# Polynomial sine on VectorE, moved waits, GpSimd rotating three quarters of the queries, and first maxima two heads at a time

## The chip, the cores and the metric

The kernel runs on the 8 cores of one Trainium2 chip. Each core takes 128 of the 4 x 256 = 1024 tokens and holds all the weights, and no core talks to another. The metric is the device time of the slowest core, in microseconds (us). Below, PE is TensorE, DVE is VectorE, ACT is ScalarE, POOL is GpSimd and SP is SyncE, which issues nearly all DMAs.

## The reference

```
x = x + teacher attention(layernorm(x), ctx)        # 1: softmax of (ctx Wq + bq)(ctx Wk + bk)^T, 256 x 256, applied to x
x = x + MoE0(layernorm(x))                          # 2: 8 experts of 176, top 2, SiLU, and a shared expert of 352
x = x + cross attention(layernorm(x), ctx, pos)     # 3: 32 heads of width 8, axial RoPE on queries and keys, bias bout
x = x + MoE1(layernorm(x))                          # 4: 8 experts of 128, top 2, exact GELU, shared expert of 256, biases
```

RoPE needs the sine and cosine of `pos * freq` for the queries' own tokens and for the two tiles of 128 context tokens. The kernel holds them as the sines of 3 x 8 angles in each partition, `trig`, where a cosine is the sine of an angle with pi/2 added.

## The kernel before

**Layout.** Tokens lie on the 128 partitions. A product that needs more precision than fp16 is made of three fp16 products: a tile has a high part (its fp16 rounding, `_h`) and a low part (what the rounding left, `_l`). Weights arrive in fp32 and are split on the core: the high part by ACT or POOL, the low part by POOL or DVE.

**Order.** The program of each engine is written out by hand, in order, with semaphores between engines. An engine waits at the first wait that isn't met, whatever stands behind it. `link` makes an operation of DVE or POOL wait for the one before it. `stirred(k, n)` issues n matmuls of 512 columns on a constant tile, whose results nobody reads. The only work of SP after the loads is twelve small DMAs that spread the turned keys into `kz`, and the store of the output.

**Stage 1 (0 to 13 us).** PE forms Q0 and K0. DVE adds their biases (L1061, L1065), takes row maxima, ACT the exponentials. `xa` is x after the first attention (L1088), `xn["b"]` its centred rows (L1092). DVE also brings the 24 angles into a range of one turn (L1053 to L1059), and ACT takes their sine (L800) with a table of its own, ahead of the table for the exponential (L801).

**Stage 2 (13 to 36 us).** Five slabs of hidden units. For each slab s: `hidden0(s)` on PE, `half0(s)` on ACT (a tanh), `gated(s)` and the weighting L1118 on DVE, `turn0(s)` on PE, `take0(s)` on ACT, `down0` on PE. PE's order is hidden0(0), context keys and values, hidden0(1), turn0(0), hidden0(2), turn0(1), down0(0), hidden0(3), turn0(2) and so on. Beside it ACT makes the high parts of the slabs (L786) and POOL the low parts (L385), except for two pieces that DVE makes at L1008, one behind slab 0 and one behind slab 1. Then POOL rotates the keys of both context tiles with `trig` (`rotate`, L286 to L298), and PE turns them round (`keys_turn`). `xb` is the result (L1125).

**Stage 3 (36 to 69 us).** DVE makes the centred `xn["q"]` (L1131) and a root by three Newton steps (L1136, L1137). The 32 heads form 8 groups of 4. The queries come in three pieces: groups 0 and 1, groups 2 and 3, groups 4 to 7. DVE rotates the first two, POOL the last; PE turns each (`queries_turn`) and ACT copies it to `qT1`. For each group, `natural(g)` on PE forms the logits with queries on partitions, DVE takes the negated row maximum of each head (L1162, one operation for four heads), `max_turn(g)` turns queries and maxima together, ACT copies them to `qmT`, `logits(2g)` and `logits(2g+1)` form the logits again the other way round with the maximum subtracted, ACT takes the exponentials (L898), and `values(g)` sums the values. PE's loop runs g from 0 to 7 with `values` one group behind and `natural` three ahead. Behind its eight maxima DVE splits the last gate's weights into `gate_h` and `gate_l` (L1163, L1166: 16 columns each), makes `eps_c`, and only then copies the summed values of groups 0 to 3 out of PSUM (`take_values(0)`, L1147). PE turns these back in `back(0)`, which stands in its order ahead of the last four logits, followed by `attn_turn` and `project`; `xc` is the result (L1174). POOL meanwhile makes high (L399) and low (L404) parts of `w1` and `w2` in eight operations of 1280 columns each, one of them ahead of the rotation.

**Stage 4 (69 to 84.6 us).** Seven pieces of hidden units: `hidden1` on PE, `normed` on DVE, `gelu` on ACT, `weighted` on DVE, a split into high (ACT, for the last two DVE) and low (POOL, for the last two DVE), `down1` on PE.

## Time and profile before

| | |
|---|---|
| median of 3 runs | 86.15 us (85.08 to 86.19) |
| the profiled execution | 86.38 us; span of its slowest core, core 2: 84.6 us |
| spans of the eight cores | 77.5 to 84.6 us |
| busy on core 2 | PE 67.4 us (80%), DVE 57.2 (68%), POOL 51.8 (61%), ACT 43.3 (51%) |
| chain that ended last | PE 49%, DVE 28%, issue 8%, ACT 7%, DMA 4% |

The span runs from the first to the last instruction of a core, and the time has 1.8 us around it. The chain that ended last is followed back from the last instruction to whatever released each step. It changes engines all the way through, so that no one engine's busy time is the bound: what counts is who is late at each handover. The granted clock of TensorE is given as a share of 2.4 GHz; 0.50 is 1.2 GHz.

### The profile page before, as it was taken

The page shows a single profiled execution, that of the slowest core. Times are in us where ns is not written, and L with a number is a line of the kernel's source. Part 1 is how long each engine was busy: PE and PEld are TensorE (multiplying, and loading weights), DVE is VectorE, ACT ScalarE, POOL GpSimd, SP SyncE. Part 2 cuts the span into 40 slices and gives each one's busy share as a digit, 9 for nine tenths or more (in the row PEclk, how much of TensorE's full clock was granted, in tenths as well). Part 3 has the DMA queues.
Part 4 walks back from the last instruction along what each step waited for, and adds up shares of the span by engine and source line. Part 5 has one row for each costly group of instructions (what it writes and reads, how often), then busy time and mean ns, then how long its engine had stood idle before and what let it go on. Part 6 is the DMA issues. An engine that isn't in the chain of part 4 may idle for free.

```text
span 84.6 us, 1584 instructions; the slowest of 8 cores (77.5 to 84.6 us)
## 1 busy us (share of the span) xinstructions
PE 67.4 (80%) x542; PEld 43.9 (52%) x542; DVE 57.2 (68%) x178; ACT 43.3 (51%) x107; POOL 51.8 (61%) x62
## 2 busy tenths in 40 slices
PE   3996794999959999987286999994059988899770
PEld 1254351586627798854023676662055642798450
DVE  4498899888396522278998558889950527895760
ACT  4226891997942524194105657885005366197700
POOL 7428199999599994082899999999900000021800
PEclk9999999999999999999965579999655799999999
DMA  1979999999989888733231000000000000000001
GB/s 16 306 174 259 299 313 323 321 311 359 295 256 237 191 198 231 253 132 91 58 96 32 0 8 0 0 0 8 0 0 0 0 0 0 8 4 0 0 0 62
DMA packets 5706, 10.23 MB, mean 121 GB/s; under 512 B 601, under 2 KB 4290, under 8 KB 5698
## 3 DMA queue, kind: packets, MB, share of 16 engines
q1 hardware_dynamic: 5554, 10.09, 42.4%
q8 instruction: 4, 0.07, 0.3%
q10 hardware_dynamic: 144, 0.04, 0.3%
q14 instruction: 4, 0.03, 0.1%
HBM read 9.47 MB, written 0.13 MB: 114 GB/s over the span
## 4 chain that ended last, share of the span: by engine, by line
PE 49%; DVE 28%; issue 8%; ACT 7%; DMA 4%; POOL 1%; DVEq 0%
PE bank L505 8%; PE bank L533 7%; PE bank L646 5%; PE bank L630 5%; PE bank L608 5%; DMA tok_s<-in_tok 4%; DVE qa L1162 3%; PE bank L658 3%; DVE gate_h L1163 2%; DVE newton_q L1136 2%; PE bank L274 2%; PE bank L276 2%; PE bank L275 2%; PE bank L520 2%; PE bank L668 2%
## 5 line engine op out<-in xcount | busy, mean ns | idle before, releaser
L898 ACT ACTIVATE hid_h<-bank 128x512 f32<-128x512 f32 x16 | 9.6, 606 | 8.1 <-PE bank L630 8.1
L423 POOL TENSOR_TENSOR hid_l<-hid_l 128x256 f16<-128x256 f32 (+1 forms) x5 | 2.9, 581 | 16.2 <-ACT hid_l L937 16.2
L1162 DVE TENSOR_REDUCE qa<-bank 128x4 f16<-128x1024 f32 x8 | 9.7, 1227 | 3.2 <-PE bank L608 3.2
L399 POOL TENSOR_TENSOR w_h<-w_s,zero 128x1280 f16<-128x1280 f32 x4 | 9.4, 2353 | 3.4 <-DMA w_s<-in_w 3.4
L432 PE MATMUL bank<-stir 128*128 128x512 f16 x30 | 9.6, 429 | 1.3 <-POOL stir L364 1.3
L404 POOL TENSOR_TENSOR w_l<-w_s,w_h 128x1280 f16<-128x1280 f32 x4 | 10.4, 2610 | 0.2
L385 POOL TENSOR_TENSOR hid_l<-hid_s,hid_h 128x768 f16<-128x768 f32 (+1 forms) x6 | 9.2, 1554 | 1.3 <-ACT hid_h L786 1.3
L630 PEld LDWEIGHTS bank<-qmT,kz 128*128 128x128 f16 x64 | 5.6, 117 | 2.6 <-issue 1.0
L630 PE MATMUL bank<-qmT,kz 128*128 128x128 f16 x64 | 6.8, 255 | 0.1
L533 PE MATMUL bank<-down_s,act0T 128*128 128x256 f32 (+1 forms) x28 | 6.7, 379 | 0.0
L608 PE MATMUL bank<-kz,qT 128*128 128x512 f16 x16 | 6.2, 488 | 0.2 <-ACT qT L888 0.2
L646 PE MATMUL bank<-hid_h,va 128*32 128x128 f32 x128 | 6.1, 316 | 0.0
L786 ACT CAST hid_h<-hid_s 128x768 f16<-128x768 f32 (+1 forms) x8 | 6.0, 776 | 0.0
L658 PE MATMUL bank<-tok_s,hid_h 128*128 128x128 f32 x8 | 2.4, 396 | 4.1 <-DVE hid_h L1147 4.1
L533 PEld LDWEIGHTS bank<-down_s,act0T 128*128 128x128 f32 (+1 forms) x28 | 5.0, 190 | 0.5
L432 PEld LDWEIGHTS bank<-stir 128*128 128x128 f16 x30 | 3.1, 106 | 3.9 <-POOL stir L364 1.3
L380 POOL TENSOR_TENSOR hid_l<-hid_s,hid_h 128x384 f16<-128x384 f32 x4 | 3.6, 912 | 2.2 <-ACT hid_h L794 2.2
L836 ACT ACTIVATE half<-bank,half_factor 128x384 f32<-128x384 f32 (+1 forms) x5 | 2.8, 560 | 3.8 <-PE bank L505 3.7
L505 PE MATMUL bank<-hid_h,xnT_h_b 128*128 128x384 f16 (+1 forms) x20 | 4.6, 312 | 0.1
L1014 DVE SCALAR_TENSOR_TENSOR both<-half,bank 128x384 f32<-128x384 f32 (+1 forms) x5 | 2.6, 516 | 3.1 <-ACT half L836 3.1
L505 PE MATMUL bank<-hid_h,xnT_l_b 128*128 128x384 f16 (+1 forms) x20 | 4.7, 314 | 0.0
L505 PE MATMUL bank<-hid_l,xnT_h_b 128*128 128x384 f16 (+1 forms) x20 | 4.6, 312 | 0.0
(238 smaller groups left out, 173.1 us busy)
## 6 DMA issues: line engine op xcount, KB each, us to landing
hid_s<-in_hid SPq DMA_DIRECT2D x4, 768.0 KB, 10.3
w_s<-in_w SPq DMA_DIRECT2D x2, 1280.0 KB, 18.7
down_s<-in_down SPq DMA_DIRECT2D x1, 896.0 KB, 17.2
down_s<-in_down SPq DMA_DIRECT2D x1, 768.0 KB, 16.3
att_s<-in_att SPq DMA_DIRECT2D x1, 517.0 KB, 12.1
hid_s<-in_hid SPq DMA_DIRECT2D x1, 448.0 KB, 14.6
ctx_s<-in_ctx SPq DMA_DIRECT2D x1, 257.0 KB, 3.3
att_s<-in_att SPq DMA_DIRECT2D x1, 256.0 KB, 11.4
```

What stands on the lines that cost most here:

```text
L385: g.tensor_tensor(hid0_l[:, part], hid0_s[:, part], hid0_h[:, part], ALU.subtract).then_inc(hid0_low[s], 1)
L399: g.tensor_tensor(high, src, zero[:].to_broadcast(list(src.shape)), ALU.add).then_inc(w_high, 1)
L404: g.tensor_tensor(rest_of, src, high, ALU.subtract).then_inc(low, 1)
L432: mm(bank[:, k, 0:512], stir[:, 0:P], stir[:], start=True, stop=True)
L505: last = mm(place, rows["b"][:, c * P:(c + 1) * P], part, start=(kind == 0 and c == 0), stop=(kind == len(kinds) - 1 and c == DC - 1))
L533: last = mm(Y0, act0T[0:m, c], down0_s[0:m, c], start=(c == 0), stop=(c == NC0 - 1))
L608: last = mm(natural_place(g)[:, 2 * k:2 * k + 2], qT1[:, g], kz[:, 2 * k:2 * k + 2, g], start=True, stop=True)
L630: last = mm(logits_place(i)[:, j, t], kz[:, 2 * k + j, g, t * P:(t + 1) * P], qmT[:, g], start=True, stop=True)
L646: last = mm(place[r, at:at + P], va[:, t, HG * g + j], wT[:, (2 * g + j // 2) % WRING, j % 2, t], start=(t == 0), stop=(t == KT - 1))
L786: copy(hid0_h[:, piece0(s, k)], hid0_s[:, piece0(s, k)]).then_inc(hid0_high[s], 1)
L898: act(wT[:, i % WRING].rearrange("p j t q -> p (j t q)"), logits_place(i).rearrange("p j t q -> p (j t q)"), ACT.Exp, scale=SCALE).then_in ...
L1162: v.tensor_reduce(qa[:, HG * g:HG * (g + 1), MAXROW], natural_place(g), X, ALU.max, negate=True).then_inc(nmax_ready, 1)
```

## The change

- The sine leaves ACT, with its table load. DVE computes it from the reduced angles by a polynomial (`sines`, 13 linked operations with one operand in PSUM, 24 columns each), behind the weighting of slab 1. POOL's memsets no longer wait for the angles.
- Two operations go from DVE to ACT: the bias of K0, and `xn["b"]`.
- DVE's low part of slab 3 goes from behind slab 0 to behind slab 1. On ACT the high part `split0(1, 0)` goes behind `turn_high("b")`.
- POOL gets the split of the last gate's weights, and the rotation of the queries of groups 2 and 3. Its first operation on `w1` waits for `xn["q"]`. ACT copies both later pieces of the queries for it.
- DVE takes the first maxima in two operations of two heads. The first `max_turn` and the first `logits` need only two heads, and work on 64 rows. There are nine max turns.
- The turn of the last queries goes behind `natural(3)`, and DVE copies it, ahead of the maxima of group 3. `values(0)` and `natural(4)` wait for this.
- DVE makes the high part of the second half of `w2`, between `take_values(0)` and `take_values(1)`; POOL has one such operation fewer.
- `eps_c` is one operation. In stage 4 DVE makes the high parts of pieces 2, 3 and 6 and the low part of 6, ACT the high parts and POOL the low parts of the others; `weight_rows` comes one `hidden1` earlier, and the copy `combT` one `gelu` later.
- PE has one more stir ahead of the second norm's turn, two more ahead of the third's, one more ahead of the first queries' turn, and three new ones ahead of the first max turn.

```diff
@@ gpsimd
-            pool.wait_ge(ang_ready, 1)
...
             pool.wait_ge(zero_set, 1)
+            pool.wait_ge(tok_loaded, 16)
+            g.tensor_tensor(gate_h[:], gate_w[1], zero[:].unsqueeze(2).to_broadcast([P, DC, E]), ALU.add).then_inc(gate_split, 1)
+            pool.wait_ge(gate_split, 1)
+            g.tensor_tensor(gate_l[:], gate_w[1], gate_h[:], ALU.subtract).then_inc(gate_split, 1)
+            pool.wait_ge(xn_ready["q"], 1)
             high_part(0)
-            pool.wait_ge(q_ready, 1)
-            rotate(g, link, 0, q_s, None, trig[:, 0:HD], Q_HEADS[2], qa, 1, qa_ready[2])
+            for k in (1, 2):
+                pool.wait_ge(q_ready, k)
+                rotate(g, link, 0, later_queries(k), None, trig[:, 0:HD], Q_HEADS[k], qa, 1, qa_ready[k])
@@ tensor
             queries_turn(1)
+            stirred(6, 3)
             max_turn(0)
+            logits(0)
+            max_turn(1)
+            natural(2)
+            logits(1)
+            max_turn(2)
+            natural(3)
             queries_turn(2)
-            natural(2)
-            for g in range(G):
+            for g in range(1, G):
...
             hidden1(4)
+            weight_rows()
             hidden1(5)
-            weight_rows()
@@ scalar
-            act(spare[:, 1:2], spare[:, 0:1], ACT.Sin)
-            sc.wait_ge(ang_ready, 1)
-            act(trig[:], ang[:], ACT.Sin).then_inc(trig_ready, 1)
             act(spare[:, 2:3], spare[:, 0:1], ACT.Exp)
+            sc.wait_ge(qk0_psum, 2)
+            act(kT0[:], K0, ACT.Identity, bias=bk).then_inc(k0_ready, 1)
...
+            sc.wait_ge(less_b_ready, 1)
+            act(xn["b"][:], xa[:], ACT.Identity, scale=rstd["a"][:, 0:1], bias=less_b[:]).then_inc(xn_ready["b"], 1)
+
+            turn_high("b")
             split0(1, 0)
@@ vector
+            def sines():
+                link(v.tensor_scalar(TURNS, ang[:], 1.0 / (TWO_PI_HI + TWO_PI_LO), ROUND, ALU.mult, ALU.add))
+                link(v.tensor_scalar(TURNS, TURNS, -ROUND, None, ALU.add))
+                for part in (TWO_PI_HI, TWO_PI_LO):
+                    link(v.scalar_tensor_tensor(ang[:], TURNS, -part, ang[:], ALU.mult, ALU.add))
+                link(v.tensor_scalar(ANG, ang[:], 1.0, None, ALU.mult))
+                link(v.tensor_tensor(SQUARE, ANG, ang[:], ALU.mult))
+                link(v.tensor_scalar(series[:], SQUARE, SINE[-1], None, ALU.mult))
+                for term in reversed(SINE[1:-1]):
+                    link(v.scalar_tensor_tensor(series[:], series[:], term, SQUARE, ALU.add, ALU.mult))
+                v.scalar_tensor_tensor(trig[:], series[:], SINE[0], ANG, ALU.add, ALU.mult).then_inc(trig_ready, 1)
...
-                if s == 0:
+                if s == 1:
                     split0(3, 1)
-                if s == 1:
+                    sines()
                     split0(4, 1)
...
+                if g == 0:
+                    for k in range(2):
+                        v.tensor_reduce(qa[:, 2 * k:2 * k + 2, MAXROW], natural_place(0)[:, 2 * k:2 * k + 2], X, ALU.max, negate=True).then_inc(nmax_ready, 1)
+                    continue
+                if g == 3:
+                    groups, _, place = QUERIES[2]
+                    dve.wait_ge(qT1_psum, 3)
+                    v.tensor_copy(qT1[:, groups[0]:groups[-1] + 1].rearrange("p g q -> p (g q)"), place).then_inc(qT1_late, 1)
...
-            v.tensor_copy(gate_h[:], gate_w[1]).then_inc(gate_split, 1)
-            link(v.tensor_tensor(eps_c[:], rstd["q"][:], rstd["q"][:], ALU.mult))
-            dve.wait_ge(gate_split, 1)
-            v.tensor_tensor(gate_l[:], gate_w[1], gate_h[:], ALU.subtract).then_inc(gate_split, 1)
-            link(v.tensor_scalar(eps_c[:], eps_c[:], -0.5 * EPS, None, ALU.mult))
-            for piece in range(len(PIECES) - 1):
-                take_values(piece)
+            link(v.tensor_scalar(eps_c[:], rstd["q"][:], rstd["q"][:, 0:1], -0.5 * EPS, ALU.mult, ALU.mult))
+            take_values(0)
+            dve.wait_ge(w2_loaded, 16)
+            v.tensor_copy(w2_h[:, NC1 // 2:].rearrange("p c n -> p (c n)"),
+                          w2_s[:, NC1 // 2:].rearrange("p c n -> p (c n)")).then_inc(last_high, 1)
+            take_values(1)
```

## Rows read from the trace of the kernel before

**Rows 1.** Spans and granted clocks of two cores.
```profile
core 1: 77.5 us, clock 1.000
core 2: 84.6 us, clock 0.919
```

**Rows 2.** Chain that ended last, core 2: start us, us, what.
```profile
56.81 1.92 DVE gate_h L1163
...
61.51 0.70 DVE hid_h L1147
...
69.44 0.44 DVE xc L1174 x2
```

**Rows 3.** Timeline of POOL, core 2: start us, us, engine line op, tiles, [idle before].
```profile
36.17 2.47 POOL L399 TENSOR_TENSOR w_h<-w_s,zero 128x1280 f16<-128x1280 f32 x1 [3.38 <-DMA w_s<-in_w]
...
56.38 2.32 POOL L399 TENSOR_TENSOR w_h<-w_s,zero 128x1280 f16<-128x1280 f32 x1
58.78 2.60 POOL L404 TENSOR_TENSOR w_l<-w_s,w_h 128x1280 f16<-128x1280 f32 x1
```

**Rows 4.** Timeline of PE, core 2, stage 3.
```profile
41.75 0.28 PE L590 MATMUL bank<-ident,qa 128*128 128x128 f16 x2 [2.13 <-DVE qa L298]
...
50.10 0.60 PE L608 MATMUL bank<-kz,qT 128*128 128x512 f16 x2
...
62.26 0.69 PE L658 MATMUL bank<-tok_s,hid_h 128*128 128x128 f32 x2 [4.10 <-DVE hid_h L1147]
```

**Rows 5.** Two windows of core 2; the granted clock follows POOL's entry.
```profile
44.00:46.00 2.00, 1.25 (x9) 0.80 (x9) 2.00 (x2) 0.69 (x3) 2.00 (x1) 0.50 0.23 58
...
64.00:66.00 2.00, 2.00 (x30) 1.23 (x26) 0.49 (x2) 0.50 (x2) 0.00 (x0) 0.50 0.00 0
```

**Rows 6.** Chain that ended last, core 1, from the first query rotation.
```profile
38.85 0.08 DVE turn_cos L288
...
46.61 0.54 PE bank L608 x2
...
56.90 0.44 PE bank L658 x2
...
62.37 0.44 DVE xc L1174 x2
```

**Rows 7.** Timeline of PE, core 2, stage 1.
```profile
5.07 0.69 PE L458 MATMUL bank<-ctx_s 128*128 128x256 f32 x2
...
7.09 1.10 PE L463 MATMUL bank<-kT,qT 128*128 128x256 f32 x4 [0.89 <-DVE kT L1065]
```

**Rows 8.** Timeline of ACT, core 2: an operation on 256 columns with a pointer bias.
```profile
36.16 0.51 ACT L876 ACTIVATE hid_l<-xb,less_q 128x256 f32<-128x256 f32 x1
```

**Rows 9.** Timeline of DVE, core 2, stages 1 to 3.
```profile
5.08 0.40 DVE L1058 SCALAR_TENSOR_TENSOR ang<-turns,ang 128x24 f32<-128x24 f32 x2
...
13.13 0.99 DVE L1092 TENSOR_SCALAR xn_b<-xa,less_b,rstd_a 128x256 f32<-128x256 f32 x1
...
22.46 0.96 DVE L1008 TENSOR_TENSOR hid_l<-hid_s,hid_h 128x768 f16<-128x768 f32 x1 [1.49 <-ACT hid_h L786]
...
25.93 0.86 DVE L1118 SCALAR_TENSOR_TENSOR act<-both,comb,bank 128x112 f32<-128x112 f32 x3
...
37.35 1.30 DVE L1136 SCALAR_TENSOR_TENSOR newton_q<-rstd_q,nhalf_q 128x1 f32<-128x1 f32 x1
...
39.78 0.28 DVE L288 SCALAR_TENSOR_TENSOR turn_cos<-bank,rstd_q,trig 128x64 f32<-128x64 f32 x1
```

**Rows 10.** Timeline of POOL, core 2, stage 2.
```profile
15.79 6.46 POOL L385 TENSOR_TENSOR hid_l<-hid_s,hid_h 128x768 f16<-128x768 f32 x4 [0.17 <-ACT hid_h L786]
...
24.34 0.62 POOL L286 TENSOR_TENSOR turn_cos<-k_s,trig 128x256 f32<-128x256 f32 x1
...
32.11 0.67 POOL L298 TENSOR_TENSOR ka<-turned,ka 128x256 f16<-128x256 f32 x1
```

**Rows 11.** Timeline of PE, core 2, stage 2.
```profile
28.47 0.49 PE L520 MATMUL bank<-tok_s,act 128*128 128x128 f32 x3
```

**Rows 12.** Chain that ended last, core 2, stage 4.
```profile
79.07 0.68 POOL hid_l L423
79.80 0.28 PE bank L274
```

More of the change, by code:

```diff
@@ L138, in xattn_moe_kernel @@
         act0T = sb("act0T", P, NC0, P)
-        ang, turns, trig = (sb(n, P, 3 * HD) for n in ("ang", "turns", "trig"))
+        ang, series, trig = (sb(n, P, 3 * HD) for n in ("ang", "series", "trig"))
         k_s = sb("k_s", P, KT, D)
@@ L203, in xattn_moe_kernel @@
         qa_ready = [sem(f"qa_ready{k}") for k in range(3)]
+        qT1_late = sem("qT1_late")
         qmT_psum, qmT_ready, lgT_psum, w_ready = (sem(n) for n in ("qmT_psum", "qmT_ready", "lgT_psum", "w_ready"))
@@ L221, in xattn_moe_kernel @@
         GATE_F0 = bank[:, 4, 0:E]
+        TURNS, ANG, SQUARE = (bank[:, 7, (i + 1) * 32:(i + 1) * 32 + 3 * HD] for i in range(3))
         K1, V1 = (bank[:, k].rearrange("p (t d) -> p t d", t=KT) for k in (5, 6))
@@ L312, in first_piece, with later_queries @@
             return slice((2 * k + w) * n, (2 * k + w + 1) * n)
+        def later_queries(k):
+            heads, first = Q_HEADS[k], Q_HEADS[1].start
+            return q_s[:, HD * (heads.start - first):HD * (heads.stop - first)]
         block = ctx.enter_context(nc.Block())
@@ L571, in _ @@
                 keys_turn(part)
-            stirred(2, 1)
+            stirred(2, 3)
             turn("q")
@@ L595, in natural @@
                 for k, (groups, *_) in enumerate(QUERIES):
-                    if g == groups[0]:
+                    if g == groups[0] and k < 2:
                         pe.wait_ge(qT1_ready, k + 1)
+                    if g == groups[0] and k == 2:
+                        pe.wait_ge(qT1_late, 1)
                 if g == 0:
-                    pe.wait_ge(q_ready, 1)
+                    pe.wait_ge(q_ready, 2)
                 if g == 1:
@@ L609, in natural, with max_turn @@
                 last.then_inc(nat_psum, 1)
-            def max_turn(g):
-                pe.wait_ge(nmax_ready, g + 1)
-                if g == 0:
+            def max_turn(m):
+                g = max(m - 1, 0)
+                pe.wait_ge(nmax_ready, m + 1)
+                if m == 0:
                     pe.wait_ge(qT1_ready, 1)
-                if g >= 1:
-                    pe.wait_ge(qmT_ready, g)
-                tr(QM_T, qa[:, HG * g:HG * (g + 1)].rearrange("p h s -> p (h s)"), ident16[:]).then_inc(qmT_psum, 1)
+                if m >= 1:
+                    pe.wait_ge(qmT_ready, m)
+                heads = slice(0, HG // 2) if m == 0 else slice(HG * g, HG * (g + 1))
+                tr(QM_T[0:SLOT * (heads.stop - heads.start)], qa[:, heads].rearrange("p h s -> p (h s)"), ident16[:]).then_inc(qmT_psum, 1)
             def logits(i):
                 g, k = i // 2, i % 2
-                pe.wait_ge(qmT_ready, g + 1)
+                pe.wait_ge(qmT_ready, g + 2 if i else 1)
+                rows = qmT[:, g] if i else qmT_half[:]
+                deep = rows.shape[0]
                 if i == 1:
@@ L629, in logits @@
                     for t in range(KT):
-                        last = mm(logits_place(i)[:, j, t], kz[:, 2 * k + j, g, t * P:(t + 1) * P], qmT[:, g], start=True, stop=True)
+                        last = mm(logits_place(i)[:, j, t], kz[0:deep, 2 * k + j, g, t * P:(t + 1) * P], rows, start=True, stop=True)
                 last.then_inc(lgT_psum, 1)
@@ L882, in _ @@
             sc.wait_ge(q1_psum, len(QUERIES))
-            act(q_s, QUERIES[2][1], ACT.Identity, scale=rstd["q"][:, 0:1]).then_inc(q_ready, 1)
+            for k in (1, 2):
+                act(later_queries(k), QUERIES[k][1], ACT.Identity, scale=rstd["q"][:, 0:1]).then_inc(q_ready, 1)
             def take_queries(k):
@@ L945, in _ @@
             gelu(2)
+            gelu(3)
             sc.wait_ge(combT_psum, 1)
             nc.scalar.mul(combT[:], COMB_T, 0.5).then_inc(combT_ready, 1)
-            gelu(3)
-            high1(2)
             gelu(4)
-            high1(3)
             gelu(5)
+            gelu(6)
             high1(4)
-            gelu(6)
+            high1(5)
         @block.vector
@@ L1054, in _ @@
             link(v.tensor_tensor(ang[:], ang[:], phase, ALU.add))
-            link(v.tensor_scalar(turns[:], ang[:], 1.0 / (TWO_PI_HI + TWO_PI_LO), ROUND, ALU.mult, ALU.add))
-            link(v.tensor_scalar(turns[:], turns[:], -ROUND, None, ALU.add))
-            for part in (TWO_PI_HI, TWO_PI_LO):
-                link(v.scalar_tensor_tensor(ang[:], turns[:], -part, ang[:], ALU.mult, ALU.add))
-            v.tensor_scalar(ang[:], ang[:], PI_BELOW, -PI_BELOW, ALU.min, ALU.max).then_inc(ang_ready, 1)
             dve.wait_ge(qk0_psum, 1)
@@ L1139, in _ @@
             v.memset(spare_v[:], 0.0).then_inc(rstd_q_ready, 1)
-            for k in range(2):
-                dve.wait_ge(q1_psum, k + 1)
-                rotate(v, link, 0, QUERIES[k][1], rstd["q"][:, 0:1], trig[:, 0:HD], Q_HEADS[k], qa, 1, qa_ready[k])
+            dve.wait_ge(q1_psum, 1)
+            rotate(v, link, 0, QUERIES[0][1], rstd["q"][:, 0:1], trig[:, 0:HD], Q_HEADS[0], qa, 1, qa_ready[0])
             def take_values(piece):
```

102 lines of the change are left out of this document (56 added, 46 removed).

## The prediction

> **What bounds the kernel now.** I read the cores first. The slowest core, core 2, spans 84.6 us at a mean granted clock of 0.919, and core 1 spans 77.5 us at 1.000 [rows 1]. The work is the same, so the slowest core's stalls and lost clock are what to look for. Next comes the chain that ended last, where `gate_h`, a cast of 16 columns, takes 1.92 us, and `take_values(0)` starts only at 61.51 [rows 2]. POOL's timeline says why [rows 3]. Its operation on `w2` from 56.38 ends at 58.70, just where `gate_h` ends; the next one ends at 61.38, just ahead of `take_values(0)`. DVE isn't working there. It stands behind POOL, twice. PE pays: it is idle for 4.10 us ahead of `back(0)` [rows 4].
>
> The windows show the second price. The granted clock is 0.50, that is 1.2 GHz, in 64:66, after this idle time, and also in 44:46, after the 2.13 us in which PE waited for the first rotated queries [rows 4, 5]. On core 1, which lost no clock, `back(0)` to `xc` takes 62.37 - 56.90 = 5.47 us [rows 6]; on core 2 it takes 69.44 - 62.26 = 7.18 [rows 2, 4]. So 1.7 us of core 2's span are clock lost behind the stall. In the same way core 2 needs 50.10 - 39.78 = 10.3 us from the first rotation to `natural(4)` [rows 4, 9], and core 1 46.61 - 38.85 = 7.8 [rows 6].
>
> **The change part by part**, on core 2's profiled execution.
>
> *Stage 1.* K0 is complete at 5.07 + 0.69 = 5.76, and the energies start at 7.09, released by DVE's `kT` [rows 7]. On ACT the bias costs about 0.5 us (the nearest row has 0.51 [rows 8]) and no longer stands behind DVE's angles and statistics: energies at about 6.35, -0.74. The whole chain up to `xa` follows. `xn["b"]` took 0.99 us on DVE [rows 9]; ACT takes 0.5 to 0.6, with about 0.05 for the handover: -0.35. PE's second stage starts 1.1 us earlier. The bounds are 0.7 and 1.3.
>
> *Stage 2 gives this back.* DVE now does `split0(3, 1)`, 13 sine operations and `split0(4, 1)` between slabs 1 and 2. A linked operation on 24 columns takes 0.20 us, with the gap about 0.22 [rows 9], so the sines take 2.9 us. With the head start and nothing ahead of `gated(1)`, slab 1's weighting is done at about 21.6. `split0(3, 1)` has two SBUF inputs, like the operations that stalled above. POOL's low parts follow each other every 6.46 / 4 = 1.62 us [rows 10], the first of them now 0.7 us later since ACT makes its high part later; POOL is then at work until about 22.7, so the split runs 22.8 to 23.8 (0.96 [rows 9]). The sines end at 26.7, the other split at 27.3, `gated(2)` and the weighting (0.55 and 0.86 [rows 9]) at 28.7. PE takes these at 28.47 now [rows 11], and would be ready for them at 26.7. So it waits 2 us, and passes `turn0(2)` 0.3 us later than before. If POOL doesn't hold the split up, it is 0.9 earlier; if the operations on PSUM take 0.27 instead of 0.22, 0.9 later.
>
> The keys point the same way. POOL's rotation ran from 24.34 to 32.78 [rows 10], 8.4 us, of which some 0.4 were a collision with DVE. It now waits for the sines and the split: 27.3 to 35.4. PE wants the keys at about 35.6. What was a reserve of 2.5 us is used up. I take +0.3 for `xb`, between -0.9 and +1.0.
>
> *The third norm.* POOL's first operation on `w1` now starts after `xn["q"]`, at about 36.85 instead of 36.17, and lasts 2.3 to 2.5 us [rows 3]. DVE's first Newton step, which stood behind it for 1.30 us [rows 9], still does, and until 39.2. The first rotation starts at 40.35 against 39.78 [rows 9]: +0.27 besides the 0.3. The core where `w1` lands early never had this stall and gets it: up to 1.2 us on a core that isn't the slowest. Bounds 0 and +0.6. The added stirs fill waits of PE, as the first rotation is later than they end.
>
> *Start of the loop.* The first max turn no longer needs DVE's second rotation, and half a reduction is 0.7 us. But PE comes to it through `natural(1)`, `queries_turn(1)` and three stirs (0.65 us at full clock, 1.3 at half). POOL's rotation of 64 columns costs between 1.05 us (a quarter of the 4.2 us that each of the two key tiles of 256 took [rows 10]) and 4.2; I take 2.3, as eight operations have their fixed part, and it ends at about 43, in time. Then `values(0)` and `natural(4)` stand behind a DVE copy that itself waits for `queries_turn(2)`. Going through the order at half clock, `natural(4)` comes 10.9 us after the first rotation starts, where it was 10.3; at full clock 8.1 where it was 7.8. I take +0.6. The bounds are -1.3 (the second rotation's time wholly gained) and +1.2.
>
> *The stall.* With the gate split gone, `take_values(0)` follows the last maxima at once and is done before PE comes for it. -4.1, and the clock behind it -1.7 [rows 4 to 6]. If the clock still falls there, only -4.1.
>
> *What is late next.* DVE's cast of 1280 columns costs between 0.8 and 1.6 us: 768 columns with two inputs took 0.96 [rows 9], which is 1.6 for 1280; half of this is my lower end, an estimate, as it reads only one input. It must wait for the end of the POOL operation under way, up to 2.6 us [rows 3]. `take_values(1)` is wanted 2.4 us after `back(0)`. POOL's two rotations move its queue 2.4 us later. By that queue the cast becomes ready shortly ahead of a boundary on a core at full clock, and on a core that lost clock it waits till about 0.4 us after `back(0)` starts; both are in time, so 0. Missing the boundary costs 1.3 us.
>
> The SBUF — State Buffer page of the Trainium skill, section Who interferes with whom, says that casts in a two-port mode and DVE operations with two SBUF inputs exclude GpSimd's reads for a whole instruction, whoever comes first. It speaks against putting this cast on DVE. By it alone an arrival at random would wait 1.2 us and mostly be hidden. The trace agrees for the 16 columns that took 1.92 us [rows 2, 3].
>
> *Stage 4.* POOL's low part starts at 79.07 and PE goes on at 79.80 [rows 12]. With `weight_rows` earlier, two high parts on DVE and `combT` off the way of `gelu(3)`, these come about 0.9 us sooner, and PE's own order then binds. -0.7, between -0.2 and -1.0.
>
> **Sum:** 0.3 + 0.27 + 0.6 - 4.1 - 1.7 - 0.7 = -5.3 us. 86.38 - 5.3 = 81.1. The profiled execution was 0.2 us above the median of 86.15, so 80.9.
>
> **The rivals.**
>
> *No clock is lost.* The 2.8 us between 10.9 and 8.1 fall away on every core if PE's wait for the first queries, now about 2 us with the longer stirs, doesn't lower the clock. For it: core 1 kept 1.000. Against it: now all cores get the stall of the first Newton step, and one core of eight is enough. 80.9 - 2.8 = 78.1. Chance 0.23.
>
> *The cast is late, or another handover slips.* The cast arrives just behind a boundary of POOL's queue, +1.3, or a handover in stage 2 or in the first turns of the loop comes at the upper end of its bounds (+0.7 each) as well: 82.2 to 83.3. For it: the times at which DVE and POOL meet are known here to some 0.5 us only. Against it: a core that lost clock, as the slowest one did, comes to `back(1)` late enough to hide the wait. Chance 0.20.
>
> *Most is given back.* The new 2 us wait of PE ahead of `turn0(2)` lowers the clock for part of stage 2 (+1.7, what the later stall cost) and the cast is late as well: about 84.5, within 2% of before. Chance 0.10.
>
> *Slower.* The mechanism is the sines. They hold `turn0(2)`, the granted clock falls to 1.2 GHz there as it did after a wait of 2.13 us [rows 4, 5], and stays low for the rest of stage 2 and the keys' turn. That is 7.5 us of PE work that takes twice as long: 80.9 + 7.5 = 88.4. It decides from 5.3 us of such work on. For it speaks that DVE gets 2.9 us of new work in a stage where PE waits for DVE; against it, that core 2 lost only 2.5 us after its wait. Chance 0.05.
>
> *That the stall does not go* would need another operation of DVE ahead of `take_values(0)` that stands behind POOL. There is only `eps_c`, one column; others of one column stalled only where they read two tiles from SBUF, as the Newton step did, and this one reads `rstd` alone. I put it with the late handovers.
>
> **How the numbers follow.** The forecast, 80.9, has 0.42; its own range is 79.6 to 82.2. Faster by over 2% (below 84.4) holds the forecast, the first two rivals: 0.85. Within 2%, about what a measurement of this kernel can tell from no change: 0.10. Slower: 0.05. The range of 8 in 10 takes in all of the forecast's, the first rival down to a little below its value, and the second: 77.8 to 83.4.
>
> **What would show it.** PE's idle time ahead of L658 for `back(0)` under 0.5 us. A PE wait of about 2 us ahead of `turn0(2)`, released by DVE. The first Newton step at 1.3 us or more on all cores. The cast to `w2_h` longer than 1.6 us where it stands behind POOL. Low clock after 42 us on some cores and on none after `back(0)`. It would be wrong if `xb` came over 1 us later than before, if PE waited in the loop for `qT1_late` by more than 0.5 us per group, or if the low clock spread into stage 2.

## The result, and the profile after

The changed kernel takes 80.96 us (median of 4 runs, 80.56 to 81.37) where the kernel before took 85.8 us beside it (85.08 to 86.19). The ratio is 0.942, with an interval of 0.924 to 0.960. The forecast was 80.9. The profiled execution took 81.08 us, with a span of 79.3 us on its slowest core. In some executions the cores of one die run at a lower clock whatever the kernel; the ratios leave these out, the medians do not, and where an experiment below has no interval, too few others were left.

Spans and granted clocks of the cores after, to be read beside [rows 1]:

```profile
core 2: 78.1 us, clock 1.000
core 3: 76.3 us, clock 1.000
core 4: 79.3 us, clock 0.957
core 5: 76.2 us, clock 1.000
...
core 7: 75.8 us, clock 0.999
```

Now core 4 is the slowest, at 0.957 instead of core 2's 0.919. The chain that ended last, on core 4 (start us, us, what), answers to [rows 2]:

```profile
22.02 2.17 DVE hid_l L1042
...
37.78 1.53 DVE newton_q L1175
...
58.58 0.57 PE bank L672 x16
...
64.56 0.44 DVE xc L1219 x2
```

No DVE operation stands between the last `values` (L672) and `back(0)`. DVE's timeline on the same core (start us, us, engine, line, operation, tiles, idle before) shows why:

```profile
56.58 1.23 DVE L1208 TENSOR_REDUCE qa<-bank 128x4 f16<-128x1024 f32 x1 [0.39 <-PE bank L630]
57.72 0.20 DVE L1209 TENSOR_SCALAR eps_c<-rstd_q 128x1 f32<-128x1 f32 x1
57.96 0.69 DVE L1185 COPY hid_h<-bank 128x512 f32<-128x512 f32 x1
58.56 1.16 DVE L1212 CAST w_h<-w_s 128x1280 f16<-128x1280 f32 x1
```

Between the last maxima and `take_values(0)` there is only the new `eps_c`, 0.20 us, though POOL is inside an operation that began at 56.42 (the third of its rows below). DVE's cast starts at 58.56 and ends at about 59.7; POOL's last low part waits for it. POOL's timeline, core 4:

```profile
26.96 0.93 POOL L291 TENSOR_TENSOR turn_cos<-k_s,trig 128x256 f32<-128x256 f32 x1 [1.88 <-DVE trig L1091]
...
36.96 2.32 POOL L407 TENSOR_TENSOR w_h<-w_s,zero 128x1280 f16<-128x1280 f32 x1 [1.16 <-DVE xn_q L1170]
...
56.42 2.62 POOL L415 TENSOR_TENSOR w_l<-w_s,w_h 128x1280 f16<-128x1280 f32 x1
59.80 2.62 POOL L415 TENSOR_TENSOR w_l<-w_s,w_h 128x1280 f16<-128x1280 f32 x1 [0.76 <-DVE w_h L1212]
```

PE's timeline on core 4 answers to [rows 4] and [rows 11]. The wait of 4.10 us ahead of `back(0)` (L684, the last row) is gone. Two waits of 1.64 us are there, ahead of `turn0(2)` (L540), where there was none (one of 1.04 ahead of `turn0(1)` is gone), and ahead of the first queries (L610), where there were 2.13:

```profile
28.84 0.55 PE L540 MATMUL bank<-tok_s,act 128*128 128x128 f32 x3 [1.64 <-DVE act L1157]
...
42.11 0.28 PE L610 MATMUL bank<-ident,qa 128*128 128x128 f16 x2 [1.64 <-DVE qa L303]
...
59.09 0.44 PE L684 MATMUL bank<-tok_s,hid_h 128*128 128x128 f32 x2
```

The windows of core 4 answer to [rows 5]; the granted clock follows POOL's entry. It is 0.50, the level of 1.2 GHz, behind the second of these waits, and 1.00 behind `back(0)`:

```profile
44.00:46.00 2.00, 1.83 (x7) 0.52 (x5) 1.93 (x3) 0.51 (x2) 1.94 (x7) 0.50 0.28 68
...
62.00:64.00 2.00, 1.63 (x7) 0.90 (x7) 0.84 (x4) 0.83 (x4) 0.42 (x1) 1.00 0.00 0
```

The spans of the two slowest cores, 84.6 and 79.3, differ by 5.3 us. By stretches, core 2 before and core 4 after:

| stretch | before | after | difference | forecast |
|---|---|---|---|---|
| start to the first product on `ctx` | 4.06 | 4.32 | +0.26 | none, the loads' landing |
| from there to `xb` | 31.39 | 31.55 | +0.16 | +0.3 |
| `xb` to the first rotation | 4.33 | 4.56 | +0.23 | +0.27 |
| rotation to `natural(4)` | 10.32 | 10.66 | +0.34 | +0.6 |
| `natural(4)` to `back(0)` | 12.16 | 8.00 | -4.16 | -4.1 |
| `back(0)` to `xc` | 7.18 | 5.47 | -1.71 | -1.7 |
| `xc` to the last operation | 12.54 | 12.14 | -0.40 | -0.7 |

### The profile page after: what moved, and what is told of

Same layout as the page of the kernel before. It is cut to its first block, busy times and chain, and to the rows that moved or that the text cites. A ratio compares the mean times of both kernels' runs of the same rounds, so it can differ in the third digit from the quotient of the medians.

```text
span 79.3 us, 1615 instructions; the slowest of 8 cores (75.8 to 79.3 us)
## 1 busy us (share of the span) xinstructions
PE 67.5 (85%) x550; PEld 43.7 (55%) x550; DVE 53.1 (67%) x176; ACT 41.8 (53%) x106; POOL 52.7 (66%) x72
## 4 chain that ended last, share of the span: by engine, by line
PE 58%; DVE 24%; ACT 6%; DMA 4%; issue 4%; DVEq 0%
PE bank L630 6%; PE bank L656 6%; PE bank L553 6%; PE bank L672 6%; PE bank L525 5%; DMA ctx_s<-in_ctx 4%; DVE hid_l L1042 4%; PE bank L279 3%; PE bank L281 3%; PE bank L280 3%; DVE newton_q L1175 3%; DVE act L1157 2%; PE bank L684 2%; PE bank L452 2%; PE bank L694 2%
## 5 line engine op out<-in xcount | busy, mean ns | idle before, releaser
L452 PE MATMUL bank<-stir 128*128 128x512 f16 x37 | 11.9, 440 | 1.3 <-POOL stir L373 1.3
L1208 DVE TENSOR_REDUCE qa<-bank 128x4 f16<-128x1024 f32 x7 | 8.6, 1228 | 3.5 <-PE bank L630 3.5
L393 POOL TENSOR_TENSOR hid_l<-hid_s,hid_h 128x768 f16<-128x768 f32 (+1 forms) x6 | 9.8, 1671 | 1.5 <-ACT hid_h L815 1.5
L443 POOL TENSOR_TENSOR hid_l<-hid_l 128x128 f16<-128x128 f32 (+1 forms) x6 | 3.3, 561 | 9.7 <-ACT hid_l L972 8.5
L407 POOL TENSOR_TENSOR w_h<-w_s,zero 128x1280 f16<-128x1280 f32 x3 | 7.0, 2321 | 1.2 <-DVE xn_q L1170 1.2
L452 PEld LDWEIGHTS bank<-stir 128*128 128x128 f16 x37 | 3.9, 110 | 4.6 <-issue 1.6
L656 PE MATMUL bank<-qmT,kz 128*128 128x128 f16 x60 | 5.8, 237 | 0.1
L656 PEld LDWEIGHTS bank<-qmT,kz 128*128 128x128 f16 x60 | 4.7, 108 | 2.0 <-ACT qmT L926 0.7
L672 PE MATMUL bank<-hid_h,va 128*32 128x128 f32 x128 | 5.1, 279 | 0.0
L873 ACT ACTIVATE act0T<-bank 128x384 f32<-128x384 f32 (+1 forms) x5 | 2.3, 452 | 4.5 <-PE bank L540 4.5
```

The source lines that it names most:

```text
L393: g.tensor_tensor(hid0_l[:, part], hid0_s[:, part], hid0_h[:, part], ALU.subtract).then_inc(hid0_low[s], 1)
L407: g.tensor_tensor(high, src, zero[:].to_broadcast(list(src.shape)), ALU.add).then_inc(w_high, 1)
L452: mm(bank[:, k, 0:512], stir[:, 0:P], stir[:], start=True, stop=True)
L656: last = mm(logits_place(i)[:, j, t], kz[0:deep, 2 * k + j, g, t * P:(t + 1) * P], rows, start=True, stop=True)
L672: last = mm(place[r, at:at + P], va[:, t, HG * g + j], wT[:, (2 * g + j // 2) % WRING, j % 2, t], start=(t == 0), stop=(t == KT - 1))
L1208: v.tensor_reduce(qa[:, HG * g:HG * (g + 1), MAXROW], natural_place(g), X, ALU.max, negate=True).then_inc(nmax_ready, 1)
```

## The experiments

The theory: the gain is that DVE no longer stands behind POOL ahead of `take_values(0)`, and the clock behind that wait; all the rest is small and in part negative. The rival: the rest of the change carries some of it. Each experiment was measured in a series together with the kernel before, the changed kernel in a series of its own. The kernel before took 85.45 to 86.81 us in the five series, so that a difference of less than about 1 us between medians of two series shows nothing by itself.

**The gate's split alone.** The kernel before, with the split on POOL, and `eps_c` left in its two operations:

```diff
             pool.wait_ge(zero_set, 1)
+            pool.wait_ge(tok_loaded, 16)
+            g.tensor_tensor(gate_h[:], gate_w[1], zero[:]..., ALU.add).then_inc(gate_split, 1)
+            pool.wait_ge(gate_split, 1)
+            g.tensor_tensor(gate_l[:], gate_w[1], gate_h[:], ALU.subtract).then_inc(gate_split, 1)
...
-            v.tensor_copy(gate_h[:], gate_w[1]).then_inc(gate_split, 1)
             link(v.tensor_tensor(eps_c[:], rstd["q"][:], rstd["q"][:], ALU.mult))
-            dve.wait_ge(gate_split, 1)
-            v.tensor_tensor(gate_l[:], gate_w[1], gate_h[:], ALU.subtract).then_inc(gate_split, 1)
```

> The kernel before, with one part of the change: GpSimd splits the last gate's weights, ahead of its first operation on w1, and VectorE keeps only the two steps of eps_c. Theory (VectorE stands behind GpSimd's operations on w2, 4.1 us on the slowest core, and the lost clock behind it 1.7 us): PE's idle time ahead of back(0) goes from 2.3 to 4.1 us to nearly nothing on every core, granted clock stays 1.00 behind it, and the time falls by 4.5 to 5.8 us, to 80.0 to 81.5, most of what the whole change brought. Rival (the whole change is needed, since take_values(0) then waits for something else, or the gain came from stages 1, 2 and 4): idle time ahead of back(0) stays above 1.5 us, time 83 us or more.

It took 83.24 us against 85.91, ratio 0.983 (0.973 to 0.993): about half of the gain by the medians. The expectation was missed; the rival, in which `take_values(0)` then waits for something else, came true on three cores. DVE's timeline on core 7, whose span of 81.4 us was the longest, and POOL's beside it:

```profile
56.48 2.12 DVE L1167 TENSOR_TENSOR eps_c<-rstd_q 128x1 f32<-128x1 f32 x1
...
58.83 1.02 DVE L1151 COPY hid_h<-bank 128x512 f32<-128x512 f32 x2
```

```profile
56.27 2.31 POOL L399 TENSOR_TENSOR w_h<-w_s,zero 128x1280 f16<-128x1280 f32 x1
58.66 2.61 POOL L404 TENSOR_TENSOR w_l<-w_s,w_h 128x1280 f16<-128x1280 f32 x1
```

A product of one column takes 2.12 us, till POOL's operation ends. It reads one tile, but as both tensor inputs. On cores 1, 3 and 7 it took 2.12 to 2.24 us and PE waited 1.65 to 1.76 us ahead of `back(0)`; on the other five it took 0.15 to 0.20 us and PE did not wait.

**Both edits alone.** As above, and `eps_c` in one operation, with `rstd["q"]` as tensor and as one-column scalar.

```diff
-            link(v.tensor_tensor(eps_c[:], rstd["q"][:], rstd["q"][:], ALU.mult))
...
-            link(v.tensor_scalar(eps_c[:], eps_c[:], -0.5 * EPS, None, ALU.mult))
+            link(v.tensor_scalar(eps_c[:], rstd["q"][:], rstd["q"][:, 0:1], -0.5 * EPS, ALU.mult, ALU.mult))
```

> The kernel before with the gate's split on GpSimd and eps_c in the one-operation form, whose only tile from SBUF is rstd, with rstd again as pointer scalar. In the run with the two-operation form three cores stood 1.7 us ahead of back(0), and there the product of rstd with itself took 2.12 us. Theory (an operation that reads two tiles from SBUF stands behind GpSimd, one with a pointer scalar does not): eps_c takes 0.2 us on all cores, no core waits over 0.2 us ahead of back(0), time 81.0 to 82.5, that is 0.8 to 2.2 us less than with the two-operation form. Rival (any first operation of VectorE behind the maxima collides): the stall sits on the new eps_c, time 83 to 83.5.

80.75 us (80.06 to 84.61, five of the six under 81.1), against 86.81 for the kernel before in the same series. No core waited ahead of `back(0)`, and on core 7 the same value came in 0.20 us:

```profile
56.84 0.20 DVE L1167 TENSOR_SCALAR eps_c<-rstd_q 128x1 f32<-128x1 f32 x1
57.08 0.69 DVE L1151 COPY hid_h<-bank 128x512 f32<-128x512 f32 x1
```

Behind `back(0)` no core lost clock: it was 5.46 to 5.47 us to `xc` on all eight. So these two edits bring what the whole change brings (the two medians come from two series, in which the kernel before took 86.81 and 85.8). The form of `eps_c` is worth about as much as the split: 83.24 to 80.75, also from two series.

**The stall put back** into the changed kernel: both edits undone.

> The changed kernel with the gate's split back on VectorE, behind the last maxima. Theory: gate_h waits for the end of the GpSimd operation under way, 0.5 to 2.6 us, but gate_l does not wait, because GpSimd's next operation, the low part of w2's second half, now waits for VectorE's cast, which stands behind it. So PE's idle time ahead of back(0) is 0.5 to 1.8 us and the time 0.8 to 1.8 us more than with the change, 81.8 to 82.8. Rival (the two small operations are slow by themselves or always collide): both operations take about 2 us, idle time 3 to 4 us, time 84 us or more.

84.58 us, ratio 0.993 (0.984 to 1.002): no gain is left that stands clear of its interval. It lies 1.8 us above the expected range, since the expectation took POOL to be at its last operation but one. On five cores it is not; DVE stands once till a boundary of POOL and once for a whole operation, and PE waits 3.36 us ahead of `back(0)`. On cores 3, 4 and 7 only `gate_h` stands, for 2.32 to 2.63 us, and PE waits 2.0 to 2.3. DVE, core 0, and POOL:

```profile
54.66 1.27 DVE L1205 CAST gate_h<-tok_s 128x16 f16<-128x16 f32 x1
...
56.03 2.58 DVE L1208 TENSOR_TENSOR gate_l<-tok_s,gate_h 128x16 f16<-128x16 f32 x1
```

```profile
53.58 2.32 POOL L407 TENSOR_TENSOR w_h<-w_s,zero 128x1280 f16<-128x1280 f32 x1
55.97 2.60 POOL L415 TENSOR_TENSOR w_l<-w_s,w_h 128x1280 f16<-128x1280 f32 x1
```

**The sine back on ACT**, with its range reduction and its table (`sines()` left out, the bias of K0 still on ACT):

> The changed kernel with the sine back on ScalarE (its table first, then the bias of K0, then the table of the exponential), and the range reduction back at the start of VectorE. Theory (the 13 operations on VectorE hold turn0(2) by 1.6 us and GpSimd's keys by more): PE's wait of 1.64 us ahead of turn0(2) goes, xb comes 1.3 to 1.8 us earlier, the first Newton step stalls less as GpSimd now waits for w1 to land, and the time falls by 1.0 to 2.0 us, to 79.0 to 80.0. Rival (the wait is hidden by something else, the keys or the loads): xb no earlier than 0.3 us, time within 0.5 us of the changed kernel. A second rival: the table load for the exponential holds the first exponentials, xa 0.5 us or more later, and this eats half of it.

79.56 us, ratio 0.938 (0.920 to 0.956) against 85.91. The wait ahead of `turn0(2)` is gone, and from the energies to `xb` it takes 27.31 us instead of 28.94 (core 0 here and core 4 of the changed kernel, the slowest of each). But the energies themselves come later, as the bias of K0 now stands behind the sine on ACT. PE on core 0, then DVE's `xb`:

```profile
4.04 1.22 PE L477 MATMUL bank<-ctx_s 128*128 128x256 f32 x2
...
7.11 1.17 PE L483 MATMUL bank<-kT,qT 128*128 128x256 f32 x4
```

```profile
34.42 0.42 DVE L1171 SCALAR_TENSOR_TENSOR xb<-bank,xa 128x256 f32<-128x256 f32 x1 [3.23 <-PE bank L553]
```

They start 3.07 us behind the first product on `ctx` instead of 2.61, and from that product to `xb` it is 30.38 us instead of 31.55. So the sine on DVE loses about 1.2 us net; the two medians are 1.4 apart. `xb` came less early than expected, and the first Newton step did not stall less: 1.52 to 2.05 us.

**The Newton step freed by moving POOL**: its first operation on `w1` behind its rotations of the queries.

```diff
-            pool.wait_ge(xn_ready["q"], 1)
-            high_part(0)
             for k in (1, 2):
...
+            high_part(0)
             low_part(0)
```

> The changed kernel with GpSimd's first operation on w1 behind its two query rotations instead of ahead of them. Theory: the first Newton step falls from 1.52 to 0.22 us on all cores, the first rotation comes 1.3 us earlier, PE's wait for the first rotated queries shrinks from 1.64 to about 0.35 us, so that no core loses clock at 42 us, and the slowest core gains 1.3 plus up to 2.8 us: time 77.0 to 79.5. Rival (the granted clock falls anyway, or the first queries are late for another reason): only the 1.3 us, time 79.5 to 80.0, or nothing, 80.5 to 81.3.

80.18 us, ratio 0.951 (0.932 to 0.971), above the expected range. The step took 0.22 us and the clock at 42 us was kept on all cores, so that `back(0)` came at 54.4 to 55.2 us (55.6 to 59.1 in the changed kernel). Then the gain was lost: `xn_c` took 1.83 to 2.59 us on all cores, and from `xc` to the last operation it was 13.4 to 15.35 us instead of 12.14 to 12.18. On four cores (2, 3, 5 and 6) the granted clock also fell to 0.50 for some us, at 62 to 69, behind PE's wait for `xn_c`. On core 3, DVE's timeline and POOL's:

```profile
61.20 2.58 DVE L1222 TENSOR_SCALAR xn_c<-xc,rstd_q,less_c 128x256 f32<-128x256 f32 x1
```

```profile
58.46 5.17 POOL L415 TENSOR_TENSOR w_l<-w_s,w_h 128x1280 f16<-128x1280 f32 x2
```

POOL's queue ends at 63.63 there, against 61.67 on core 3 of the changed kernel, while `xc` comes 1.1 us sooner (60.48 for 61.55): the next norm runs into its last operation.

**The Newton step freed by its form**: the changed kernel with the factor and the old value as one-column scalars. No engine's order is touched.

```diff
-                link(v.scalar_tensor_tensor(newton["q"][:], rstd["q"][:], nhalf["q"][:, 0:1], rstd["q"][:], ALU.mult, ALU.mult))
-                link(v.scalar_tensor_tensor(rstd["q"][:], newton["q"][:], 1.5, rstd["q"][:], ALU.add, ALU.mult))
+                apart_step("q", rstd["q"])
```

> The changed kernel with the three Newton steps of the third norm written with pointer scalars (as those of the first two norms are), so that none reads two tiles from SBUF. GpSimd's queue is unchanged. Theory: the first step takes 0.27 us instead of 1.52, the three together 1.0 us less, PE's wait for the first rotated queries falls from 1.64 to about 0.6 us and the clock holds on most cores; time 78.0 to 80.0. Unlike in the run with GpSimd's first operation moved, xn_c does not stand behind GpSimd's last one, as GpSimd still ends by about 61 us. Rival (the pointer form stands behind GpSimd too): stall of 1.2 us or more on the first step, time 80.5 to 81.5.

78.95 us against 86.81. On core 1 no step is over 0.27 us (DVE's timeline first, then PE's), and PE waits 0.50 us for the first queries:

```profile
39.19 0.27 DVE L1095 TENSOR_SCALAR newton_q<-rstd_q,nhalf_q 128x1 f32<-128x1 f32 x1
39.50 0.21 DVE L1096 TENSOR_SCALAR rstd_q<-newton_q,rstd_q 128x1 f32<-128x1 f32 x1
```

```profile
42.40 0.28 PE L610 MATMUL bank<-ident,qa 128*128 128x128 f16 x2 [0.50 <-DVE qa L303]
```

**Both: sine on ACT and the form of the Newton steps.**

> The changed kernel with both: the sine on ScalarE (79.56 by itself) and the pointer form of the Newton steps. If the two gains are independent it is 79.56 less what the pointer form brings by itself, 77.0 to 78.6. If both only shorten the same wait for the first rotated queries, it is no better than the better one of the two, about 79.0.

77.92 us, 8.9 us under the 86.81 of the kernel before and 1.0 under the 78.95 of the Newton form alone, in the same series. The two gains nearly add up.

**More stirs.** Eleven instead of four ahead of `queries_turn(0)`:

```diff
-            stirred(2, 4)
+            stirred(2, 11)
             queries_turn(0)
```

> The changed kernel with 11 stirs instead of 4 ahead of the first queries' turn, so that TensorE's wait of 1.64 us there is filled but for about 0.1 us; nothing else. Theory (that wait is what lowers the granted clock at 42 us on four of the eight cores, which cost the slowest core 2.6 us between its first rotation and natural(4)): granted clock 1.00 from 40 to 60 us on all cores, this interval 8.1 us on all of them instead of 8.1 to 10.7, time 78.8 to 80.2. Rival (the clock there falls with the load of the whole chip, not with the wait): clock falls on as many cores, time 80.5 to 81.5 or more.

79.52 us, as expected. All eight cores are at 1.000, with spans of 76.4 to 77.9, and from the first rotation to `natural(4)` it is 8.05 to 8.06 us on all of them. PE's timeline on core 4, where the Newton step stood 2.19 us: the matmuls fill the wait, of which 0.80 us are left.

```profile
39.35 2.54 PE L452 MATMUL bank<-stir 128*128 128x512 f16 x11
42.68 0.28 PE L610 MATMUL bank<-ident,qa 128*128 128x128 f16 x2 [0.80 <-DVE qa L303]
```

**No added stirs.** The changed kernel without the seven that it adds:

> The changed kernel without the seven stirs that the change adds (one ahead of the second norm's turn, two ahead of the third's, one ahead of the first queries' turn, three ahead of the first max turn). Theory: stirs cost no time, since PE waits there anyway, and those ahead of the queries' turn keep the granted clock; without them more than the four cores (0, 1, 4 and 6 of the changed kernel) show 0.5 at 42 to 50 us, and the slowest core loses what it already lost: 80.9 to 82.0 us. Rival: the added stirs are too few to matter, as the stall of the first Newton step is longer than they are: the same four cores at 0.5, 80.6 to 81.2. Second rival: the three ahead of the first max turn are on the path at low clock (1.3 us), and without them the loop starts earlier: 79.7 to 80.4.

80.77 us (79.67 to 81.54). Six cores had a low clock (0.956 to 0.978) instead of four, as the theory had it, yet the time is within the spread of the changed kernel: the slowest core has lost clock in either. The seven stirs are worth nothing that could be measured here. They cost something too: on the two cores that kept their clock, the first rotation to `natural(4)` took 7.73 and 7.76 us without them, against 8.05 with them.

**Stage 4 as before** in the changed kernel:

> The changed kernel with stage 4 as before: ACT makes the high parts of pieces 0 to 4, POOL their low parts, DVE both of 5 and 6, weight_rows behind hidden1(5), combT ahead of gelu(3). Theory by the two traces: from xc to the end 12.5 us instead of 12.14, 81.3 us in all. Rival, my term as predicted (0.7): 12.8, 81.6. Second rival: the 0.4 us between the traces came from elsewhere in stage 4 (the gate's chain, the start of hidden1): 12.1 to 12.2, 80.9 to 81.0.

81.71 us (81.56 to 81.76). From `xc` to the last operation it took 12.61 to 12.63 us on all cores, where the changed kernel takes 12.14 to 12.18. The edits in stage 4 are worth 0.47 us on the traces, near the first theory and not the 0.7 of the forecast. The median lies at the upper of the two values, but it comes from another series than 80.96. PE, with the old stage 4 (core 2), and then in the kernel before (core 2), waits once for POOL's low part:

```profile
74.08 0.27 PE L279 MATMUL bank<-w_h,hid_l 128*128 128x256 f16 x1 [0.46 <-POOL hid_l L443]
```

```profile
78.90 0.28 PE L274 MATMUL bank<-w_h,hid_l 128*128 128x256 f16 x1 [0.37 <-POOL hid_l L423]
```

In the changed kernel this wait is gone.

**Three edits on the kernel before**: the gate's split, `eps_c`, and the form of the Newton steps.

> The kernel before with three edits alone: the gate's weights split on POOL, eps_c in one operation, and the Newton steps of the third norm with their factors as one-column scalars, so that none reads two tiles from SBUF. Theory (the stalls of DVE behind POOL and the clock behind them are the whole of what can be had cheaply): the stall of 1.30 to 1.76 ahead of the first rotation goes and the clock at 42 us is kept on most cores, 1.3 to 2.0 us less than the 80.75 of the first two edits: 78.7 to 79.6. Rival: what was late behind Newton is the landing of other things (the second rotation on DVE, 1.3 us), and the wait of PE for it still lowers the clock: 80.0 to 80.8. From a time within 0.5 us of the changed kernel with the same Newton steps (78.95) it follows that the rest of the change is worth nothing measurable.

80.12 us against 85.45, so the theory missed, and the rival had the number. DVE on core 4, and POOL:

```profile
35.30 2.23 DVE L1135 TENSOR_SCALAR xn_q<-xb,less_q 128x256 f32<-128x256 f32 x1
```

```profile
35.06 2.32 POOL L399 TENSOR_TENSOR w_h<-w_s,zero 128x1280 f16<-128x1280 f32 x1 [2.67 <-DMA w_s<-in_w]
```

`xn_q` itself stands behind the operation that had just begun. It reads one tile, and took 1.07 to 2.23 us on four cores, 0.35 on the others. This is no consequence of the new Newton form: in the kernel before it took 1.13 to 2.12 us on five cores (1, 3, 4, 5 and 6), where that operation of POOL was under way, as on core 1 (DVE, then POOL):

```profile
35.70 1.33 DVE L1131 TENSOR_SCALAR xn_q<-xb,less_q 128x256 f32<-128x256 f32 x1
```

```profile
34.56 2.32 POOL L399 TENSOR_TENSOR w_h<-w_s,zero 128x1280 f16<-128x1280 f32 x1 [2.18 <-DMA w_s<-in_w]
```

Nor does it set the time here. On the two slowest cores, 5 and 7, `xn_q` took 0.35 us; PE waited 1.39 us for the first queries there, and on core 7 the clock fell at 44 us, as in the rival.

**Four edits**: the same, and POOL waits for `xn["q"]` ahead of that operation.

```diff
+            pool.wait_ge(xn_ready["q"], 1)
             high_part(0)
```

> The three edits on the kernel before, and a fourth, which is part of the change too: POOL's first operation on w1 waits for xn_q. In the trace with three edits xn_q took 1.07 to 2.23 us on cores 2, 3, 4 and 6, where this operation had begun before it, and 0.35 on the others; two of those four (4 and 6) lost clock at 38 to 44 us. Theory (this wait is what is left to have, the price of the fourth edit is a later start of w1 that nothing waits for): xn_q 0.35 us and the clock kept at 38 to 44 on all cores, 79.0 to 79.7 us. Rival (the slowest cores are those whose contexts land late, core 5 with 77.9 and no stall of xn_q, or that lose clock at 44 to 50, as core 7 did): 79.8 to 80.3.

80.35 us (79.22 to 81.71), ratio 0.929 (0.916 to 0.942) against 85.86. The median is the rival's, but the spread takes in the theory's range too, so it is the trace that decides. `xn_q` took 0.35 us on all cores, yet the clock was 1.00 only till 42 us and fell on five cores at 42 to 50, and four of these are the slowest ones (77.9 to 78.5): the rival. PE and DVE on core 1, in the start of the loop:

```profile
41.18 0.28 PE L595 MATMUL bank<-ident,qa 128*128 128x128 f16 x2 [1.39 <-DVE qa L298]
...
43.49 0.29 PE L595 MATMUL bank<-ident,qa 128*128 128x128 f16 x2 [0.52 <-DVE qa L298]
44.63 0.23 PE L623 MATMUL bank<-ident,qa 128*128 128x128 f16 x1 [0.86 <-DVE qa L1166]
```

```profile
42.64 0.79 DVE L298 TENSOR_TENSOR qa<-turned,qa 128x64 f16<-128x64 f32 x1
```

DVE and POOL rotate queries side by side here, with two tensor inputs in most operations. DVE's second rotation takes 2.38 us (41.05 to 43.43); its last operation, the row of 0.79 us, ends just behind one of POOL (42.63 to 43.35). The first rotation in the changed kernel with the same Newton steps, eight operations of the same sizes, takes 1.47 (40.87 to 42.34), some of it beside POOL too. PE waits three times. In that kernel POOL has all but the first rotation and the first max turn needs two heads only: from the first rotation to `back(0)` it is 15.9 us instead of 16.84 on cores at full clock, and in the profiled execution no core was under 0.997. With the 0.4 of stage 4 this is about the difference between 80.35 and 78.95 us (two series, with 85.86 and 86.81 for the kernel before). So the rest of the change seems to be worth something once the Newton steps don't stall. Otherwise two prices stand against it. One is the sine. The other is where the first meeting with POOL in stage 3 falls. With the gate's split and `eps_c` alone, two cores (0 and 7) have the stall of the first Newton step, 1.3 us, and PE waits 2.1 us for the first queries there; on five others `xn_q` stands 1.43 to 2.37 us, and PE does not wait at that place. In the changed kernel all eight have the Newton stall and PE waits at least 1.64 us for the first queries on each. That these two prices are the whole of it was not tried.

## Why the prediction was right, and where it was not

**The stall** (-4.1) and **the clock behind it** (-1.7) measured -4.16 and -1.71: read from one core's 4.10 us and from the difference to core 1, both held. These are the slowest core's: in the kernel before PE waited 3.85 to 4.10 us ahead of `back(0)` on cores 2, 5 and 7, and 2.30 to 2.84 on the others. The attribution was too coarse. The sum gives the -4.1 to the gate's split; the split alone gives 2.67 us of 4.84, since `eps_c` in its old form takes its place on three cores. The paragraph on what would keep the stall named `eps_c`, rightly said that the new form is free, and gave as the reason that it reads `rstd` alone. The old form reads `rstd` alone too and took 2.12 us behind POOL: what differs is that it reads it as both tensor inputs. And one tensor input is not always free either, as `xn_q` shows in the kernel before. The price of the old form stood nowhere.

**Stage 1** was put at -1.1 (0.7 to 1.3) and measured -0.74, from the first product on `ctx` to the turn of `xn_b`: 10.12 to 9.38 us. The energies came 2.61 us behind that product instead of 3.03, so 0.42 sooner and not 0.74: K0 itself was complete 0.25 us later behind it (5.33 + 0.94 = 6.27 at 4.32). `xn["b"]` on ACT was sized right, -0.32 of -0.35. **Stage 2**: the wait ahead of `turn0(2)` is 1.64 us (put at 2) and the sines took 2.77 (put at 2.9). The split behind POOL took 2.25, as the forecast had it. `xb` came at +0.16 against +0.3: stage 1 brought 0.36 less than forecast and stage 2 took back 0.90 instead of 1.4, and the two misses nearly cancel. Beside the same operations before [rows 9, 10], POOL's rotation of the keys starts at 26.96, released by `trig`, where it started at 24.34.

**Newton step**: 1.52 us on all cores (2.20 and 1.76 on two), as foretold, and +0.23 of +0.27. The prediction has cores on which `w1` landed early and which had no stall before. Only core 7 was like that: from `xb` to the first rotation it took 3.26 us and takes 4.56 now. On five others `xn_q` stood (1.13 to 2.12 us), and the new wait of POOL takes this away; they took 3.6 to 4.6 us before and take 4.55 to 4.8 now. **Start of the loop**: +0.34 of +0.6, and 8.06 of 8.1 us on cores at full clock. The term for half clock was too large.

**Stage 4** is the term that was mis-sized: -0.7 forecast, -0.40 measured, -0.47 when undone by itself. The forecast moved the high parts ahead and let PE's order bind. That order does bind: on the chain of core 4 after, from 73.65 to 76.70, only 0.15 us aren't PE's matmuls. What was overrated is how much of the 0.9 us PE had waited before: its wait for POOL's low part was 0.37 us, and 0.46 with the old stage 4 in the changed kernel.

**The cast** took 1.07 to 1.16 us where it came in time and 2.14 to 2.31 behind POOL, on cores 0, 1 and 6; with POOL idle beside it, in the experiment with the stall put back, it took 0.82. Cores 0, 1 and 6 had lost clock, and it was hidden there, as the forecast had it. On core 0:

```profile
57.62 2.31 DVE L1212 CAST w_h<-w_s 128x1280 f16<-128x1280 f32 x1
```

The SBUF — State Buffer page of the Trainium skill, section Who interferes with whom, holds that a cast in a two-port mode and a GpSimd operation exclude each other for a whole instruction, whichever comes first; the 2.31 us agree. POOL's 0.76 us of idle time ahead of its last low part is no sign of this, since that operation waits for the cast's result.

**The rivals.** Clock was lost on cores 0, 1, 4 and 6 after 42 us and on none behind `back(0)`, so the forecast and not "no clock is lost" came about; a core at full clock passes from the first rotation to `back(0)` in 16.06 us, core 4 in 18.66, 2.6 of the 2.8 us put for it. More stirs realise that rival: 79.52, not 78.1, since the spans then are 76.4 to 77.9. The longest is core 7's. It starts the first product on `ctx` at 4.58, and its four matmuls of the energies take 2.04 us where core 4's take 1.10, at a granted clock given as 1.00 on both; core 2 of the changed kernel shows the same 2.04. Why is open. The cast wasn't late. The low clock did not spread into stage 2, although PE waits 1.64 us there on all cores. The page's row of granted clocks (40 slices of the span, in tenths, core 4) is below nine only from about 44 to 52 us:

```profile
PEclk9999999999999999999999555799999999999999
```

The forecast's total was closer than its terms, and that is luck: +0.26 of the loads' landing is in no term, `xb` and the loop's start were put too high by 0.14 and 0.26, and stage 4 too high a gain by 0.30. The parts miss by up to 0.5 us and the sum by less than 0.1.

## What to carry to other kernels

Where a kernel has GpSimd at work in long operations, search the VectorE queue for tiny operations with two tensor inputs in SBUF, one tile twice among them, and give one of them as a one-column scalar. Casts stand as well, and so do wide operations with one tensor input. One such form and the move of a 16-column split were worth as much as the whole change here, and a second form a further 2 us. Look for stalls on every core and not only on the slowest: which operation meets the GpSimd instruction differs from core to core with the landing of the loads. When such a stall goes, look at once for the next operation that meets the same GpSimd instruction, and for the wait that now lowers TensorE's clock; a queue that is moved to avoid one meeting arranges another. Work put on the engine that the others wait for (the sine on VectorE) can be hidden in a gain of another edit, so it is timed by itself.

## What the runs showed of the hardware that was not expected

- A product of one column of a tile with itself stood 2.12 us behind GpSimd, and the same value with the second factor as a one-column scalar took 0.20 us in the same place. The Newton step went from 1.52 to 0.27 in the same way.
- `xn_q` and `xn_c`, 256 fp32 columns with one tensor input and scalars, stood too: 0.35 and 0.41 us alone, up to 2.38 (with the gate's split alone) and 2.59 us behind GpSimd.
- Waits of PE of 1.64 us have another sequel at another place: none in stage 2; in the start of the loop a granted clock of 0.50 for some 7 us on core 4 and some 3.4 us on cores 0, 1 and 6 (which waited 2.32, 1.64 and 1.87 us), and none on the other four, which waited 1.64 as well. What tells them apart was not settled.
